# A graph layer with a maximum over neighbours: own products moved into the loop, a reordered opening, five rotating PSUM banks for the picks

## The chip, the cores and the metric

One Trainium2 chip, one of its cores. The metric is the device time of one execution in microseconds (us), median of three runs.

## The reference

6250 nodes with 128 features; 206250 edges sorted by target (`dst`), a self loop for each node among them. For every node the layer takes the maximum over its edges of a linear message, adds the input and normalises the row.

```python
x_i, x_j = x[dst], x[src]
feat = concatenate([x_i, x_j - x_i], axis=-1)          # 256 wide
msg = feat @ W.T + b                                   # W is 128 x 256
out = segment_max(msg, dst, num_segments=6250)
out = where(isfinite(out), out, 0.0)
y = layernorm(x + out, axis=-1)
```

Split W into W1 (for x_i) and W2 (for x_j - x_i): the message is x_i (W1 - W2)' + b + x_j W2'. The first part depends on the target alone (the **own product**), so the maximum is only taken over the rows B = x W2'.

## The kernel before

Node n is written as n = 50 h + l, with h in 0..124 on the partitions (`HI`) and l in 0..49 (`LO`) in the free dimension. Four neighbouring l make a **group**, 13 groups in all, the last with two l. B goes to HBM as `table` and, split into three bf16 parts, stays in SBUF as `parts`. Each node's edges are served in two ways at once.

**Picks.** For each node at most one edge goes into each of the 50 source tiles t by matmul. TensorE makes `dot(n)` (a code product in `p_dot`), ScalarE turns it into a one-hot matrix (`one_hot`), TensorE multiplies the three parts by it (`pick(n)`, three matmuls of 500 columns, L831). Two tiles t make a pair, and VectorE takes a pair's maximum into an accumulator (`gather_max`, L1323). 13 groups x 25 pairs = 325 pairs; `reached` counts them. `p_pair` is two PSUM tensors of two banks each: before an even tile, TensorE waits until VectorE has taken the pair before the last. A group ends with a fold of the accumulator (L1338), a transposition on TensorE (`turn_max`, L841, into its own bank `p_M`) and `take_max` (L1240), which folds the group into M.

**Gathers.** What does not fit goes by indirect DMAs of GpSimd. A block is eight gathers into one of four buffers (`RING`): 50 static blocks (one for each l, 400 gathers, index `stage`), 14 list blocks (112 gathers, index `list_key`), 7 blocks of list ends (50 gathers). There are 71 blocks, in the order static 0 to 30, list 31 to 44, static, ends, static. Block k may be gathered once VectorE has folded block k - 4 (`clear`, semaphore s_folded). VectorE folds a block in `serve`, called from `next_max` when `served * BLOCK_TIME + 7 < reached`. Before block 26 GpSimd reads three windows of the list (L577, `WINDOW_AT`), for which VectorE must have made `look_i` (L1156); VectorE waits for them in `take_list` (L1179), which makes the list's index.

**VectorE's program** sets the order of much of this. It counts edges (L996; ScalarE does half of the later ones, L647), which gives positions `pos_i` for 50 gathers of edge keys (L543); then for each of three pieces of l (0 to 7, 8 to 23, 24 to 49) it sorts keys (`prepare`, which ends in `stage`, L1087) and makes bit codes (`place`, ends L1217), then `make_list`, `take_list` and `place(2)`. In between, `between()` calls one `next_max` each, so the picks go at the pace of VectorE's other work until place(2) has ended. After that `next_max` follows `next_max`. Before place(1) has ended, `reached` can't pass 45.

**End.** After the last pair TensorE transposes x again (L871), makes the own products of each group in f32 (L881 the bias, L884 the product), ScalarE copies between, VectorE adds them (`finish`, L1398 to L1414, and `norm_factors`, L1387), ScalarE scales (L706) and SyncE writes out (L475). `finish` is interleaved with the blocks that are not yet folded. x is loaded a second time for it (L467).

## Time and profile before

| | us |
|---|---|
| median of 3 runs (961.41 to 969.84) | 963.2 |
| the profiled execution, own time | 960.31 |
| its span, first to last instruction | 958.6 |
| VectorE busy | 788.1 |
| TensorE busy (matmul) | 724.3 |
| GpSimd busy | 644.0 |
| ScalarE busy | 535.0 |

A busy GpSimd is not a busy queue: after each gather's recorded time there is a gap of 0.3 us that the profile shows as "issue", in which nothing is waited for. Waits of an engine are put down to the semaphore's releaser. Since each engine works through its own program in order, a wait counts only if the engine has no slack afterwards.

### The profile page before, as it was taken

What the parts mean: (1) busy time and instruction counts of PE and PEld (TensorE: products, weight loads), DVE (VectorE), ACT (ScalarE), POOL (GpSimd) and SP (SyncE); (2) the same over time, 40 slices, a digit from 0 to 9 for tenths busy, and PEclk for the clock granted to TensorE, in tenths of its full rate; (3) what the DMA queues carried; (4) which work ended last, traced back from release to release, by engine and by line L of the source; (5) the groups of instructions that cost most, each with busy time, mean ns of one, the idle gap of its engine ahead of it and who ended that gap; (6) DMA issues with size and microseconds to landing.
All of it is one profiled execution on the core that took longest, in us unless ns stands there. A gap on an engine that the chain in (4) does not pass through costs nothing.

```text
span 958.6 us, 11731 instructions
## 1 busy us (share of the span) xinstructions
PE 724.3 (76%) x3193; PEld 354.2 (37%) x3193; DVE 788.1 (82%) x1425; ACT 535.0 (56%) x892; POOL 644.0 (67%) x648
## 2 busy tenths in 40 slices
PE   3740598946868777777779888887899999978474
PEld 3630234313324333333334343432434444455242
DVE  5669699998999999997997877778676767777676
ACT  2990366633655535444547665666677777762234
POOL 6377777637777777724777777666677777777700
PEclk9775699987999979998999999999999999995555
DMA  8631111101111121101111332223211111452212
GB/s 228 194 91 14 38 50 48 48 18 46 47 47 48 48 47 44 39 20 36 47 48 53 97 97 94 88 90 97 85 50 55 51 50 53 126 114 63 74 49 62
DMA packets 33179, 64.47 MB, mean 67 GB/s; under 512 B 11511, under 2 KB 19378, under 8 KB 32847
## 3 DMA queue, kind: packets, MB, share of 16 engines
q0 software_dynamic: 19824, 38.82, 14.9%
q1 hardware_dynamic: 13287, 24.83, 8.7%
q8 instruction: 31, 0.51, 0.2%
q14 instruction: 37, 0.30, 0.1%
HBM read 49.08 MB, written 15.36 MB: 67 GB/s over the span
## 4 chain that ended last, share of the span: by engine, by line
PE 29%; DVE 24%; issue 7%; POOL 3%; ACT 2%; DMA 0%; DVEq 0%; ACTq 0%; POOLq 0%
PE p_pair L831 19%; DVE mid L1323 8%; PE p_dot L817 5%; DVE mid L1269 4%; POOL mid L556 3%; DVE mid L1250 2%; PE p_turn L805 2%; DVE mid L1127 1%; PE p_pair L884 1%; PE p_pair L881 1%; DVE mid L1129 1%; ACT mid L680 1%; DVE mid L1131 1%; DVE mid L1126 1%; DVE order L1211 0%
## 5 line engine op out<-in xcount | busy, mean ns | idle before, releaser
L831 PE MATMUL p_pair<-mid,parts_sb 126*128 126x500 bf16 (+1 forms) x1950 | 520.8, 378 | 115.9 <-DVE mid L1323 106.5
L680 ACT ACTIVATE mid<-p_dot,code_bias 126x500 bf16<-126x500 f32 (+1 forms) x650 | 428.2, 662 | 303.3 <-PE p_dot L817 302.7
L556 POOL DMA_INDIRECT mid<-table,stage x400 | 419.0, 1048 | 149.5 <-issue 116.4
L1323 DVE TENSOR_TENSOR mid<-mid,p_pair 128x1000 f32<-128x1000 f32 (+1 forms) x312 | 359.7, 1153 | 102.1 <-PE p_pair L831 82.3
L831 PEld LDWEIGHTS p_pair<-mid,parts_sb 126*128 126x128 bf16 x1950 | 157.9, 99 | 380.1 <-ACT mid L680 211.9
L817 PE MATMUL p_dot<-mid,code_w 126*126 126x500 bf16 (+3 forms) x650 | 245.1, 377 | 0.0
L556 POOL DMA_INDIRECT mid<-table,list_key x112 | 107.2, 957 | 42.4 <-issue 32.4
L817 PEld LDWEIGHTS p_dot<-mid,code_w 126*126 126x126 bf16 (+1 forms) x650 | 91.5, 141 | 68.5 <-issue 7.2
L543 POOL DMA_INDIRECT keys_sb<-keys_dram,pos_i x50 | 48.0, 960 | 33.8 <-DVE pos_i L1003 19.0
L1250 DVE TENSOR_TENSOR mid<-mid 125x512 f32<-125x512 f32 x100 | 55.6, 556 | 14.6 <-DMA mid<-table,stage 12.8
L1059 DVE TENSOR_TENSOR order<-order 125x256 int16<-125x256 int16 (+2 forms) x126 | 57.1, 453 | 1.8
L556 POOL DMA_INDIRECT mid<-history,end_idx x50 | 48.0, 960 | 15.2 <-issue 15.2
L1060 DVE TENSOR_TENSOR order<-order 125x256 int16<-125x256 int16 (+2 forms) x126 | 53.9, 428 | 0.0
L805 PE MATMUL p_turn<-ident_bf,big 125*126 125x125 bf16 (+1 forms) x126 | 29.5, 357 | 17.5 <-DVE big L1217 17.5
L1269 DVE SCALAR_TENSOR_TENSOR mid<-mid,cap 128x128 f32<-128x128 f32 x112 | 39.4, 352 | 3.5
L881 PE MATMUL p_pair<-big,one_row 1*125 1x512 f32 (+1 forms) x26 | 25.7, 1090 | 20.2 <-ACT big L712 20.2
L672 ACT CAST mid<-p_turn 126x500 bf16<-126x500 f32 (+3 forms) x39 | 21.5, 552 | 34.3 <-PE p_turn L805 34.3
L805 PEld LDWEIGHTS p_turn<-ident_bf,big 125*126 125x126 bf16 (+1 forms) x126 | 31.4, 319 | 22.3 <-DVE big L1217 17.9
L721 ACT ACTIVATE mid<-mid,eps 125x4 f32<-125x4 f32 (+1 forms) x13 | 3.9, 297 | 56.4 <-DVE mid L1414 56.4
L805 PE MATMUL p_turn<-ident_bf,mid 125*126 125x125 bf16 (+1 forms) x24 | 6.0, 386 | 33.9 <-DVE mid L1217 32.6
L884 PEld LDWEIGHTS p_pair<-big 128*125 128x125 f32 x100 | 22.2, 325 | 18.7 <-issue 18.7
L996 DVE TENSOR_SCALAR_CACHE_REDUCE junk_dve<-mid,thr 125x448 int16<-125x448 int16 (+6 forms) x29 | 19.0, 656 | 9.5 <-DMA mid<-dst_pad,start_i 8.5
(236 smaller groups left out, 530.7 us busy)
## 6 DMA issues: line engine op xcount, KB each, us to landing
history<-mid SPq DMA_DIRECT2D x14, 512.0 KB, 2.7
mid<-table,stage POOLq DMA_INDIRECT x400, 2.5
big<-in_x_dram SPq DMA_DIRECT2D x1, 2800.0 KB
out_dram<-M SPq DMA_DIRECT2D x12, 224.0 KB
big<-in_x_dram SPq DMA_DIRECT2D x3, 672.0 KB
table<-M SPq DMA_DIRECT2D x3, 672.0 KB
mid<-table,list_key POOLq DMA_INDIRECT x112, 2.5
mid<-in_dst_dram SPq DMA_DIRECT2D x1, 1078.0 KB
```

The lines of the kernel that those rows point to most:

```text
L543: pool.indirect_dma_start(out=keys_sb[:, l, :], out_offset=None, in_=keys_dram.rearrange("(e a) -> e a", a=1), in_offset=bass.IndirectOffs ...
L556: pool.indirect_dma_start(out=rows[k % RING][:, u, :], out_offset=None, in_=source, in_offset=bass.IndirectOffsetOnAxis(ap=index, axis=0)) ...
L680: act.activation(hot[n % 4][0:CODES, 0:w], p_dot[n % 2][0:CODES, 0:w], ACT.Relu, bias=code_bias[0:CODES, 0:1]).then_inc(s_hot, 1)
L805: mm = pe.matmul(p_turn[0:(t1 - t0) * BITS, (l - l0) * HI:(l - l0 + 1) * HI], bits_bf[h][0:HI, t0:t1, :, l - PIECES[h][0]].rearrange("p t ...
L817: pe.matmul(p_dot[n % 2][0:CODES, 0:w], code_w[0:(t1 - t0) * BITS, t - t0, :], turned[g % 2][k][0:(t1 - t0) * BITS, 0:w], start=True, stop ...
L831: mm = pe.matmul(p_pair[pair % 2][:, t % 2, 0:w], parts[m][0:CODES, LO - 1 - t, :], hot[n % 4][0:CODES, 0:w], start=(m == 0), stop=(m == 2))
L881: pe.matmul(p_pair[0][0:HI, g % 2, 0:(l1 - l0) * D], one_row[0:1, 0:HI], b_row[0:1, 0:(l1 - l0) * D], start=True, stop=False, skip_group_c ...
L1059: mark(dve.tensor_tensor(z0, a0, a1, ALU.max))
L1060: mark(dve.tensor_tensor(z1, a0, a1, ALU.min))
L1250: chain(dve.tensor_tensor(r[:, 0:n, :], r[:, 0:n, :], r[:, n:2 * n, :], ALU.max))
L1269: dve.scalar_tensor_tensor(out=running[j % 2][:, u, :], in0=earlier, scalar=cap[:, c:c + 1], in1=rows[k % RING][:, u, :], op0=ALU.min, op1 ...
L1323: dve.tensor_tensor(a, a, p_pair[pair % 2][:, :, 0:w], ALU.max).then_inc(s_maxed, 1)
```

## The change

- **Own products.** TensorE makes the own product of a group (`project_own`) from the first transposition of x, which is kept, into the bank `p_turn`: five groups ahead of the loop, the other eight in it, behind tiles t = 24, 30 and 36 of groups 0 to 2. ScalarE copies each to SBUF, SyncE writes it to a new HBM tensor `own`. `make_list` waits for these writes.
- **Finishing.** `finish` is cut into three steps that also run inside `next_max`, at most one in six pairs, for the first four groups; the rest follows after the last pair. Four buffers `x_in`, `own_in` are loaded group by group, each again after the group's output was written. The second transposition and the products at the end are gone.
- **Banks.** `p_ring` has five banks: tile n goes to bank n mod 5 and waits only for the pair with tile n - 5. VectorE still takes pairs, one in five of them as two instructions (its banks are 4 and 0). `p_M` goes: the transpositions at a group's end share `p_turn` with the turned bits and the own products, with waits between them.
- **Opening.** x is loaded in two chunks early and three after the keys were written; positions of piece 0 come out in three steps; code constants and `make_codes` come before the sorting; the positions of piece 2 come after the first sort.
- **Blocks.** BLOCK_TIME 4.9 to 4.5, WINDOW_AT 26 to 30, STATIC_2 36 to 35 (15 static blocks stand at the end instead of 14).

The diff, cut; the vector block moved ahead of the others in the file and is shown where it differs:

```diff
+    FIRST_POS = [(0, 2), (2, 5), (5, 9)]
-    STATIC_1, STATIC_2 = 31, 36
-    WINDOW_AT = 26
+    STATIC_1, STATIC_2 = 31, 35
+    WINDOW_AT = 30
+    PICKS = 5
-    BLOCK_TIME = 4.9
+    OWN_FIRST = 5
+    OWN_AT = (24, 30, 36)
+    FINISH_EARLY = 4
+    FINISH_SLOTS = 4
+    FINISH_GAP = 6
+    BLOCK_TIME = 4.5
+    X_EARLY = 2
-        p_pair = [ps(f"p_pair{i}", [P, 2, 512]) for i in range(2)]
+        p_ring = ps("p_ring", [P, PICKS, 512])
-        p_M = ps("p_M", [P, 512])
+        p_M = p_turn
+        def picked(pair, w):
+            a = 2 * pair % PICKS
+            return [(p_ring[:, a:a + 2, 0:w], 0, 2)] if a + 1 < PICKS else [(p_ring[:, a:a + 1, 0:w], 0, 1),
+                                                                            (p_ring[:, 0:1, 0:w], 1, 2)]
```

VectorE (`first_places` counts piece 0 and gives its positions in three steps; `places` waits for ScalarE's counts of its piece):

```diff
+            first_places()
+            count(1)
+            places(1)
+            count(2)
...
                 sort(h)
+                if h == 0:
+                    places(2)
...
             def make_list():
                 dve.wait_ge(s_falls, 1)
+                for i in range(2):
+                    dve.wait_ge(s_own[i], 16 * len(range(i, GROUPS, 2)))
...
-                a = acc[g % 2][:, :, 0:w]
-                dve.tensor_tensor(a, a, p_pair[pair % 2][:, :, 0:w], ALU.max).then_inc(s_maxed, 1)
+                for rows_of, i, j in picked(pair, w):
+                    a = acc[g % 2][:, i:j, 0:w]
+                    ins = dve.tensor_tensor(a, a, rows_of, ALU.max)
+                ins.then_inc(s_maxed, 1)
...
                 while served[0] * BLOCK_TIME + 7 < reached[0] and can_serve():
                     serve()
+                if reached[0] >= next_finish[0] and finished[0] < FINISH_EARLY and can_finish(finished[0]):
+                    finish_step()
+                    next_finish[0] = reached[0] + FINISH_GAP
...
-            prepare(0)
             make_codes()
+            prepare(0)
...
             for _ in range(LOOKS + 3):
                 between()
+            while served[0] < WINDOW_AT - RING + 1:
+                serve()
             take_list()
...
+            while step[0]:
+                finish_step()
+            summed = finished[0]
+            while summed < GROUPS:
+                if served[0] < BLOCKS:
+                    serve()
+                if can_finish(summed):
+                    finish_sum(summed, 0)
+                    if summed > finished[0]:
+                        norm_factors(summed - 1, 0)
+                    finish_stats(summed, 0)
+                    summed += 1
```

SyncE (the x loads behind the write of the keys, the own products behind the writes of `table`; `load_group` is four DMAs, x and own product of a group):

```diff
+            for c in range(X_EARLY, CHUNKS):
+                load_x(c)
...
+            for g in range(GROUPS):
+                l0, l1 = group_lo(g)
+                sp.wait_ge(s_own_out, g + 1)
+                sp.dma_start(own[:, l0 * D:l1 * D], own_out[g % 2][0:HI, 0:(l1 - l0) * D]).then_inc(s_own[g % 2], 16)
...
+                for g in range(FINISH_SLOTS):
+                    load_group(g)
                 for g in range(GROUPS):
                     l0, l1 = group_lo(g)
                     sp.wait_ge(s_normed, again * LO + l1)
...
+                    if g + FINISH_SLOTS < GROUPS:
+                        load_group(g + FINISH_SLOTS)
```

ScalarE:

```diff
+            for g in range(OWN_FIRST):
+                take_own(g)
...
+                    if own_at(g, t - 3) is not None:
+                        take_own(own_at(g, t - 3))
+                    n = g * LO + t
+                    if (roots, 1) in finish_at and n >= 2 * finish_at[roots, 1] + 5:
+                        take_std(roots, 0)
+                        roots += 1
+                    elif (normed // GROUP, 2) in finish_at and n >= 2 * finish_at[normed // GROUP, 2] + 5:
+                        scale_and_shift(normed, 0)
+                        normed += 1
```

TensorE (the wait on s_turned stands in `turn_max`):

```diff
+            def project_own(g):
+                l0, l1 = group_lo(g)
+                n = l1 - l0
+                pe.matmul(p_turn[0:HI, 0:n * D].rearrange("p (l d) -> p l d", d=D), one_row[0:1, 0:HI],
+                          b_row[0:1, :].unsqueeze(1).to_broadcast([1, n, D]), start=True, stop=False,
+                          skip_group_check=True)
+                for l in range(l0, l1):
+                    mm = pe.matmul(p_turn[0:HI, (l - l0) * D:(l - l0 + 1) * D], xT[:, l, :], wdT,
+                                   start=False, stop=True, skip_group_check=True)
+                mm.then_inc(s_pown, 1)
...
-                if t % 2 == 0 and pair >= 2:
-                    g2, q2 = divmod(pair - 2, PAIRS)
+                if n >= PICKS:
+                    g2, q2 = divmod((n - PICKS) // 2, PAIRS)
...
+                pe.wait_ge(s_turned, min(g + 2, GROUPS) * TURNS)
...
+                    if own_at(g, t) is not None:
+                        pe.wait_ge(s_turned, (g + 1) * TURNS)
+                        if g:
+                            pe.wait_ge(s_taken, g)
+                        pe.wait_ge(s_own_out, own_at(g, t))
+                        project_own(own_at(g, t))
...
-            own_part(0)
```

## Rows read from the trace of the kernel before

**Rows 1.** The page, busy us of each engine, share of the span, instructions

```profile
PE 724.3 (76%) x3193; PEld 354.2 (37%) x3193; DVE 788.1 (82%) x1425; ACT 535.0 (56%) x892; POOL 644.0 (67%) x648
```

**Rows 2.** What GpSimd waited for, whole span: total us, times, longest

```profile
POOL mid L577 <- DVE look_i L1156: 23.3, 1, 23.3
...
POOL mid L556 <- DVE stage L1087: 16.9, 1, 16.9
POOL mid L556 <- DVEq L1273: 16.8, 9, 4.4
...
POOL mid L556 <- DVE M L1256: 7.1, 11, 2.5
```

**Rows 3.** Timeline of GpSimd: start, duration, line, what; idle before it and releaser

```profile
205.31 1.32 POOL L556 DMA_INDIRECT mid<-table,stage  x1 [16.86 <-DVE stage L1087]
...
439.25 0.94 POOL L577 DMA_INDIRECT mid<-rests,look_i  x1 [23.28 <-DVE look_i L1156]
...
910.62 0.94 POOL L556 DMA_INDIRECT mid<-table,stage  x1 [0.30 <-issue]
```

**Rows 4.** GpSimd's gathers in 205.2 to 416 and in 771 to 912: busy, mean ns, idle

```profile
L556 POOL DMA_INDIRECT mid<-table,stage x144 | 163.3, 1134 | 64.2 <-issue 40.8 <-DVE stage L1087 16.9 <-DVE M L1256 6.5
...
L556 POOL DMA_INDIRECT mid<-table,stage x111 | 106.7, 962 | 33.8 <-issue 32.9 <-DVE M L1254 0.9
```

**Rows 5.** Timelines of VectorE and ScalarE in the opening

```profile
30.13 0.49 DVE L996 TENSOR_SCALAR_CACHE_REDUCE junk_dve<-mid,thr 125x257 int16<-125x257 int16 x1 [8.52 <-DMA mid<-dst_pad,start_i]
...
61.16 0.43 DVE L1072 TENSOR_TENSOR order<-slot_no,deg 125x512 int16<-125x512 int16 x1
...
90.17 2.51 DVE L1037 TENSOR_TENSOR code_w<-p_M,turn_mask 126x2268 bf16<-126x2268 f32 x1
...
37.68 0.18 ACT L647 ACTIVATION_READ_ACCUMULATOR mid<-mid,thr_act 125x1 f32 x1
```

**Rows 6.** Windows A:B: us, busy us (instructions) of each engine, PEclk, DMA share, GB/s

```profile
108.00:205.00 97.00, 86.50 (x382) 36.56 (x382) 88.78 (x157) 64.43 (x97) 62.16 (x61) 0.97 0.15 42
...
500.00:700.00 200.00, 172.67 (x770) 78.14 (x771) 149.84 (x220) 127.06 (x193) 140.74 (x148) 0.98 0.27 86
700.00:835.00 135.00, 131.32 (x607) 58.40 (x606) 101.65 (x111) 99.21 (x155) 101.65 (x106) 1.00 0.21 59
```

**Rows 7.** VectorE's groups by form: count, busy us, mean ns, idle before, releasers

```profile
L1323 DVE TENSOR_TENSOR mid<-mid,p_pair 128x1000 f32<-128x1000 f32 x288 | 343.5, 1193 | 95.3 <-PE p_pair L831 75.7 <-ACT mid L688 13.6 <-DVE mid L1269 2.6
...
L1323 DVE TENSOR_TENSOR mid<-mid,p_pair 128x500 f32<-128x500 f32 x24 | 16.2, 674 | 6.8 <-PE p_pair L831 6.6
```

**Rows 8.** Timeline of TensorE: eight product matmuls early, a bias matmul at the end

```profile
25.68 1.04 PE L764 MATMUL p_dot<-mid,big 128*125 128x128 f32 x8
...
920.18 2.06 PE L881 MATMUL p_pair<-big,one_row 1*125 1x512 f32 x2 [5.03 <-ACT big L712]
```

**Rows 9.** Timeline of VectorE around the list

```profile
438.30 0.17 DVE L1156 TENSOR_SCALAR look_i<-look 128x3 int32<-128x3 f32 x1
...
452.89 0.27 DVE L1179 CUSTOM_DVE_ANT_0 mid<-mid 128x224 uint16<-128x224 uint16 x1
```

**Rows 10.** Timeline of VectorE from the last pair to its end

```profile
864.18 0.68 DVE L1323 TENSOR_TENSOR mid<-mid,p_pair 128x500 f32<-128x500 f32 x1 [0.49 <-PE p_pair L831]
...
865.88 0.42 DVE L1240 TENSOR_TENSOR M<-M,p_M 125x256 f32<-125x256 f32 x1 [0.58 <-PE p_M L841]
...
913.17 1.15 DVE L1250 TENSOR_TENSOR mid<-mid 125x512 f32<-125x512 f32 x2 [3.77 <-DMA mid<-table,stage]
...
919.25 0.65 DVE L1398 TENSOR_TENSOR M<-M,p_pair 125x512 f32<-125x512 f32 x1
...
924.35 0.69 DVE L1398 TENSOR_TENSOR M<-M,p_pair 125x512 f32<-125x512 f32 x1 [0.81 <-PE p_pair L884]
...
947.60 0.39 DVE L1398 TENSOR_TENSOR M<-M,p_pair 125x256 f32<-125x256 f32 x1
...
951.08 0.14 DVE L1430 TENSOR_SCALAR unsorted_i<-p_turn 1x1 int32<-1x1 f32 x1
```

More of the change, by code:

```diff
@@ L143, in build @@
         wdT = carve(big, 50688, [D])
-        b_row = carve(big, 29696, [GROUP * D])
         minus_bf = carve(mid, 57088, [P], BF16)
-        xT_end = [carve(big, 32768 + i * 2048, [GROUP * HI]) for i in range(2)]
+        x_in = [carve(big, 29696 + i * 4096, [GROUP, D]) for i in range(FINISH_SLOTS)]
+        own_in = [carve(big, 31744 + i * 4096, [GROUP, D]) for i in range(FINISH_SLOTS)]
         dst_hi = carve(mid, 0, [SPAN_HI], I32)
@@ L164, in build @@
         running = [carve(mid, 16384 + i * SLOTS * D * 4, [SLOTS, D]) for i in range(2)]
+        own_out = [carve(mid, 45056 + i * 2048, [GROUP * D]) for i in range(2)]
         hot = [carve(mid, 26624 + i * 1024, [GROUP * HI], BF16) for i in range(4)]
@@ L282, in build @@
         s_x = [sem(f"s_x{c}") for c in range(CHUNKS)]
-        s_x_again = sem("s_x_again")
+        s_finish_in = [sem(f"s_finish_in{i}") for i in range(FINISH_SLOTS)]
         s_w = sem("s_w")
@@ L307, in build @@
         s_B = sem("s_B")
-        s_pA = sem("s_pA")
-        s_pxT_end = sem("s_pxT_end")
-        s_xT_end = sem("s_xT_end")
+        s_pown = sem("s_pown")
+        s_own_out = sem("s_own_out")
+        s_own = [sem(f"s_own{i}") for i in range(2)]
         s_table = [sem(f"s_table{c}") for c in range(CHUNKS)]
@@ L989, in _, with count_dve @@
             dve.tensor_tensor(keys16, tile_f, src_f, ALU.add).then_inc(s_keys16, 1)
-            def count_dve(h):
-                l0, l1 = PIECES[h]
-                for l in range(l0 + 1, l1 + 1):
-                    if l not in ACT_LO:
+            def count_dve(l0, l1):
+                for l in range(l0, l1):
+                    if l and l not in ACT_LO:
                         at, to = max(PER_LO * l - NEAR, 0), PER_LO * l + NEAR
@@ L1313, in take_max @@
                 dve.wait_ge(s_taken, g + 1)
+                taken[0] = g + 1
             def gather_max(g, q):
@@ L1321, in gather_max, with can_finish @@
                 dve.wait_ge(s_tile, 2 * pair + 2)
-                a = acc[g % 2][:, :, 0:w]
-                dve.tensor_tensor(a, a, p_pair[pair % 2][:, :, 0:w], ALU.max).then_inc(s_maxed, 1)
+                for rows_of, i, j in picked(pair, w):
+                    a = acc[g % 2][:, i:j, 0:w]
+                    ins = dve.tensor_tensor(a, a, rows_of, ALU.max)
+                ins.then_inc(s_maxed, 1)
+            finished, step, next_finish, taken = [0], [0], [0], [0]
+            def can_finish(g):
+                if g == GROUPS:
+                    return False
+                l1 = group_lo(g)[1]
+                last = max(k for k in range(BLOCKS) if not is_list(k) and not is_ends(k) and static_lo(k) < l1)
+                return taken[0] > g and served[0] > max(last, BLOCK_ENDS + (l1 - 1) // SLOTS)
@@ new lines, in finish_stats, with norm_factors @@
+            def finish_stats(g, again):
+                l0, l1 = group_lo(g)
+                rows_in = x_in[g % FINISH_SLOTS]
+                for l in range(l0, l1):
+                    s = dve.bn_stats(stats[0:HI, l, :], rows_in[0:HI, l - l0, :])
+                chain(s)
+                for l in range(l0, l1):
+                    s = dve.bn_aggr(mean_var[0:HI, l, :], stats[0:HI, l, :])
+                s.then_inc(s_var, 1)
+            def norm_factors(g, again):
+                l0, l1 = group_lo(g)
+                dve.wait_ge(s_std, again * GROUPS + g + 1)
+                chain(dve.reciprocal(rstd[0:HI, l0:l1], std[0:HI, l0:l1]))
+                dve.scalar_tensor_tensor(out=shift[0:HI, l0:l1], in0=mean_var[0:HI, l0:l1, 0], scalar=-1.0,
+                                         in1=rstd[0:HI, l0:l1], op0=ALU.mult, op1=ALU.mult).then_inc(s_shift, 1)
@@ L1325, in _, with finish_step @@
+            def finish_step():
+                g = finished[0]
+                finish_at[g, step[0]] = reached[0]
+                if step[0] == 0:
+                    finish_sum(g, 0)
+                elif step[0] == 1:
+                    finish_stats(g, 0)
+                else:
+                    norm_factors(g, 0)
+                    finished[0] += 1
+                step[0] = (step[0] + 1) % 3
             reached = [0]
```

1058 lines of the change are left out of this document (523 added, 535 removed).

## The prediction, made before the changed kernel was run

> **What bounds the kernel now.** The page comes first: VectorE is busy 82% of the span and TensorE 76%, GpSimd 67% [rows 1]. That seems to make GpSimd the least of three, but its page share leaves out the 0.3 us between two gathers. So I next read what GpSimd waited for [rows 2]: real waits, on VectorE alone, come to 23.3 + 16.9 + 16.8 + 7.1 = 64 us, and the rest of its idle time is that issue gap. Then its timeline [rows 3]: its last gather starts at 910.62 us, 46 us after the last pair of the picks, which VectorE takes at 864.18 [rows 10]. So GpSimd's queue of 616 gathers, at 1.25 us or more each, is a chain of its own, and it outlasts the picks.
>
> A gather costs two prices [rows 4]: 1134 ns + 0.3 = 1.43 us while VectorE sorts and lists (11.5 us for a block of eight), 962 ns + 0.3 = 1.26 us (10.05 a block) while it only takes pairs and folds. The picks have two prices too. From 500 on VectorE has no other program; before that `between()` sets their pace. At full rate, 700 to 835, TensorE is busy 131 of 135 us and makes 607 matmuls, eight to a pair: 76 pairs, 1.78 us each; the list stage before it gives 770 / 8 = 96 pairs in 200 us, 2.08 each [rows 6].
>
> The tail is the third thing. Behind the last block VectorE folds (from 913.17), and the finishing of groups runs on from 919.25 to 951.2; the rest of the span, 7.4 us, is the last scaling and the last output [rows 10]. Some of that tail is TensorE's own products, since VectorE waits 0.81 us for one of them there [rows 10]. The finishing itself is VectorE's: 919.25 to 924.35 less that 0.81 is 4.3 us a group.
>
> **What the change does to VectorE's front.** Counting starts at 30.13 after 8.5 us of waiting for a gather that shares the DMA queues with x [rows 5]. Three of five x chunks now come later, so it lands sooner. I bound that gain by 0 and the 8.5 us of the wait, and it matters little: the next thing late is ScalarE's counts of piece 1, which end at 37.9 [rows 5] and don't move. From there: 13 counts of piece 2 at 0.72 us each (0.49 us in the first row, 0.68 at full width, plus its read) 9.5, positions 0.4, `make_codes` 2.5 [rows 5], so the first sort starts at 50.5 instead of 61.16. With the code taken out of the later place (2.5) and `places(2)` put in (0.8), everything behind is 12 us early. If ScalarE were held up by the late x chunks, this would shrink; the bounds are 4 and 12, and I take 12.
>
> **Own products.** One costs eight product matmuls, 1.04 us at the full clock, and a bias matmul, half of 2.06 us, the latter read at half the clock [rows 8]: 2.0 us. Five of them ahead of the loop lie in TensorE's idle time before the bits are ready. Six more fall into groups 0 and 1, where TensorE was already busy 86.5 of 97 us [rows 6]: 12.3 us of work into 10.5 us of gaps. I bound the delay by 2 and 12 us and take 4, since the ring fills some of those gaps. What is late then is `stage` of piece 1. Two more in group 2 lie where VectorE's sorting sets the pace: nothing. The nine split pairs by then cost VectorE about 0.15 each (two of 0.67 against one of 1.19 [rows 7]): 1 us. So `stage` comes at 205.3 - 12 + 4 + 1 = 198.
>
> **GpSimd's chain.** Block 8 starts at 198. Twenty-two blocks follow up to the window reads, which now stand ahead of block 30: 22 x 11.5 = 253, so 451. By then `look_i` is long there: 438.5 [rows 9] - 12 + 4 + 2.5 for splits + 4 for two blocks folded more = 437. The wait of 23.3 us goes whole, and with it the folding waits of this stretch, as BLOCK_TIME 4.5 folds two blocks more by then. The windows take 3.8: 455. Now the other side of the handoff: VectorE gets to `take_list` 14.4 us after `look_i` [rows 9], at 451, and waits there until the windows land at 457. So VectorE's own lead of 12 us is spent at this point: it goes on at 457 where before it went on at 452.9.
>
> Blocks 30 to 34 run beside place(2), 5 x 11.5 = 58: 513. List blocks need folds four behind, and VectorE folds block 31 only when `reached` passes 146.5, a few us after that. The bounds of these waits are 0 and 16.8 + 7.1 [rows 2]; I take 3, because the 4.5 pairs of a block take 9.4 us at 2.08 and a block of gathers 10.05, so folding gains on gathering. 516. Left are 10 list blocks, 4 static, 50 ends and 15 static: 282 gathers x 1.26 = 355. The last gather ends at **871** instead of 911.6.
>
> **Picks and folds at the end.** 70 x 4.5 + 7 = 322: all 71 blocks are now folded inside the loop, the last behind pair 323 of 325. So the loop can't end before GpSimd. The picks' own chain: 864.9 before, + 4 for the later `take_list`, less 0 to 12 us that a deeper ring spares in the list stage (TensorE 173 of 200 us busy there, against 131 of 135 later [rows 6]). That would be 857 to 869, and GpSimd's 871 is later. So the ring's gain is worth about nothing here: what hides it is GpSimd's chain, and if that cover goes it is worth 12 us.
>
> From 871: landing 1.6 (910.62 + 0.94 to 913.17 [rows 3, 10]), fold 1.9 (two halvings 1.15 [rows 10] and two or three short operations), two waiting pairs and the accumulator 1.8, transposition and `take_max` 1.4 (864.86 to 866.3 [rows 10]): 878. Then nine groups are left: eight at 4.3 are 34, the last 3.6 (947.60 to 951.22), then 7.4 [rows 10]. Span **923**. The profiled execution had 960.31 for 958.6 and the median is 2.9 above that, so 4.6 on top: 927. The choices above lean to the late side for the own products and the folds, so I say **925**.
>
> Two costs I put at nothing. Four groups' finishing in the loop, 17 us of VectorE, lies where it is busy 102 of 135 us [rows 6]. The reloads of `x_in` have 17 us (four groups) for a scaling, six DMA issues and a landing.
>
> A rule that speaks against this, first by the row. Gathers are slower by 172 ns each in the stretch where VectorE sorts [rows 4]. The Trainium skill, GPSIMD Engine Reference (Specifications), says that GpSimd shares its SBUF interfaces with VectorE and contends with instructions that have two SBUF inputs. By that rule more folding and finishing beside gathers costs more; at 172 ns for all 282 late gathers the sum would be 48 us higher. The row of the late stretch, with folds in it, doesn't show that.
>
> **Rivals.**
> - *The picks set the end.* If the ring saves nothing and folds and finishes stall TensorE for their whole length, the picks end at 869 + 6 blocks x 1.9 + 4 x 4.3 = 897, the span is 897 + 1.4 + 37.6 + 7.4 = 944, the time 949. For it: TensorE has under 4 us idle in 135. Against: VectorE has 33 idle there, and five banks hold more than two pairs of work.
> - *GpSimd runs freer.* Own products hidden whole, no folding wait, then the picks' floor of 857: 857 + 46.4 = 903, the time 908.
> - *Not faster (the other side).* Nine finishes, 38 us, now stand behind the last block, where before most lay between blocks. From the last gather's end to the span's end I count 52 us; before it was 47. So with the last gather at 911.6 as before the span is 964, 968 in time, and above 916 it is slower by over 1%. Mechanism: gathers beside folds and finishes get the dear price. The point is 40 us in 565 gathers, 72 ns each. For it: the 172 ns exist. Against: the late rows.
> - *The clock falls.* The picks run at 2.4 GHz (granted 1.00) in the late stretch and 0.98 in the list stage in spite of its waits [rows 6]. If TensorE, waiting for GpSimd's blocks, drops to 1.2 GHz, a pair costs up to 3.5 us and 4.5 pairs 16 us, above the 10.05 of a block; over 20 of the last blocks that is 120 us, and the time over 1000. The Trainium skill, TensorE: Matmul & The Clock Gate (A second HAM failure mode: psum-queue depth-cycling), tells of such a fall when picks cycle through PSUM banks with small gaps; by it this change would be slower. The granted clock of 0.98 with gaps is against it.
> - *The ring does nothing* even in its place, as VectorE still frees banks by pairs: the forecast stays, since it carries no gain of it.
>
> **How the numbers follow.** Forecast with its terms' spread (908 to 940) 0.52; freer GpSimd (900 to 908) 0.17; picks set the end (940 to 953) 0.17; not faster by gathers 0.10, half of it within 1%; clock 0.04. The range that leaves out under 2 in 10: 900 to 952. A measurement of this kernel can tell about 1%, so faster means under 953.6, slower above 972.8: faster 0.85, same 0.07, slower 0.08.
>
> **What would show it.** Right: GpSimd has no wait on `look_i`; its wait on `stage` ends near 198; VectorE waits for the windows near 451 to 457; the last gather ends near 871; behind it TensorE has only one group's transposition, and nine finishes of 4.3 us run without a gap. Wrong: waits of GpSimd on folds over 10 us, a mean gather above 1 us after 520, VectorE waiting for `x_in` at the end, a granted clock under 0.9 after 520, or a last pair well behind the last fold.

## The result, and the profile after

The changed kernel takes 929.15 us (median of 4 runs, 928.41 to 930.65), against 962.31 us for the kernel before beside it; the ratio is 0.964, 95% interval 0.959 to 0.970. Its profiled execution has a span of 927.6 us, where before had 958.6. The forecast was 925 in a range of 900 to 952.

The page's first part, busy time of each engine, share of the span, instructions [rows 1]:

```profile
PE 698.0 (75%) x3143; PEld 337.9 (36%) x3143; DVE 792.9 (85%) x1490; ACT 532.5 (57%) x892; POOL 644.7 (70%) x648
```

GpSimd is as busy as before (644.7 us against 644.0), VectorE 5 us more, TensorE 26 less. As neither VectorE nor GpSimd has less to do, the 31 us of span are waits of theirs. What GpSimd waited for [rows 2], in total us, times, longest:

```profile
POOL mid L1194 <- DVE stage L614: 15.5, 1, 15.5
POOL mid L1194 <- DVE M L785: 14.4, 9, 4.4
...
POOL keys_sb L1181 <- DVE pos_i L525: 8.6, 2, 5.3
POOL keys_sb L1181 <- DMA keys_dram<-mid: 7.9, 1, 7.9
```

The 23.3 us on `look_i` are gone, and so are the 16.8 us on the folding of lists; the waits for folds of static blocks have grown from 7.1 to 14.4 us (the row on L785). GpSimd's timeline [rows 3]:

```profile
201.44 0.95 POOL L1194 DMA_INDIRECT mid<-table,stage  x1 [15.54 <-DVE stage L614]
...
450.20 0.94 POOL L1215 DMA_INDIRECT mid<-rests,look_i  x1 [0.30 <-issue]
...
458.00 0.94 POOL L1194 DMA_INDIRECT mid<-table,stage  x1 [4.36 <-DVE M L785]
...
508.24 0.95 POOL L1194 DMA_INDIRECT mid<-table,list_key  x1 [2.70 <-DVE M L785]
...
875.00 0.94 POOL L1194 DMA_INDIRECT mid<-table,stage  x1 [0.30 <-issue]
```

The second piece starts 3.9 us earlier than before, the window reads wait for nothing, and the last gather ends 35.6 us earlier, at 875.94. Behind it come 51.7 us in place of 47.0. VectorE's timeline, from the first sort [rows 5] over the list [rows 9] to the end [rows 10]:

```profile
50.51 0.42 DVE L596 TENSOR_TENSOR order<-slot_no,deg 125x512 int16<-125x512 int16 x1
...
106.23 1.20 DVE L854 TENSOR_TENSOR mid<-mid,p_ring 128x1000 f32<-128x1000 f32 x1 [11.22 <-PE p_ring L1504]
...
213.04 1.22 DVE L779 TENSOR_TENSOR mid<-mid 125x512 f32<-125x512 f32 x2 [7.34 <-DMA mid<-table,stage]
...
445.75 0.39 DVE L685 TENSOR_SCALAR look_i<-look 128x3 int32<-128x3 f32 x1
...
458.64 0.27 DVE L708 CUSTOM_DVE_ANT_0 mid<-mid 128x224 uint16<-128x224 uint16 x1
...
878.38 1.15 DVE L779 TENSOR_TENSOR mid<-mid 125x512 f32<-125x512 f32 x2 [3.67 <-DMA mid<-table,stage]
...
880.10 1.38 DVE L854 TENSOR_TENSOR mid<-mid,p_ring 128x500 f32<-128x500 f32 x2
...
883.27 0.69 DVE L878 TENSOR_TENSOR M<-M,big 125x512 f32<-125x512 f32 x1
...
887.35 0.66 DVE L878 TENSOR_TENSOR M<-M,big 125x512 f32<-125x512 f32 x1
...
921.20 0.14 DVE L997 TENSOR_SCALAR unsorted_i<-p_turn 1x1 int32<-1x1 f32 x1
```

One row is new, the wait of 7.34 us at 213: VectorE folds block 8, the first gather block of the second piece, before its rows have landed. And the windows [rows 6]:

```profile
108.00:205.00 97.00, 92.14 (x416) 40.71 (x415) 91.56 (x172) 61.63 (x95) 63.48 (x61) 1.00 0.21 58
500.00:700.00 200.00, 182.35 (x824) 81.60 (x822) 170.99 (x272) 136.58 (x207) 150.37 (x156) 1.00 0.33 99
700.00:835.00 135.00, 126.24 (x566) 56.41 (x566) 110.96 (x175) 98.00 (x166) 102.76 (x106) 0.97 0.28 75
835.00:876.00 41.00, 27.89 (x178) 19.32 (x178) 22.31 (x44) 19.86 (x43) 31.14 (x33) 0.83 0.20 54
876.00:927.00 51.00, 1.17 (x6) 0.61 (x4) 39.96 (x140) 15.75 (x43) 0.00 (x0) 0.54 0.31 90
```

In 500 to 700 TensorE makes 824 matmuls where it made 770. Behind 876 it has next to nothing left to do (1.17 us).

### The profile page after: what moved, and what is told of

It reads as the page before. It is cut to its first block and busy times, and to the rows that moved or that the text cites. A ratio compares the mean times of both kernels' runs of the same rounds, so it can differ in the third digit from the quotient of the medians.

```text
span 927.6 us, 12097 instructions
## 1 busy us (share of the span) xinstructions
PE 698.0 (75%) x3143; PEld 337.9 (36%) x3143; DVE 792.9 (85%) x1490; ACT 532.5 (57%) x892; POOL 644.7 (70%) x648
## 5 line engine op out<-in xcount | busy, mean ns | idle before, releaser
L1504 PE MATMUL p_ring<-mid,parts_sb 126*128 126x500 bf16 (+1 forms) x1950 | 518.4, 376 | 114.9 <-DVE mid L854 104.7
L1194 POOL DMA_INDIRECT mid<-table,stage x400 | 413.8, 1035 | 143.9 <-issue 119.2
L854 DVE TENSOR_TENSOR mid<-mid,p_ring 128x1000 f32<-128x1000 f32 (+1 forms) x377 | 363.7, 979 | 74.6 <-PE p_ring L1504 63.7
L1504 PEld LDWEIGHTS p_ring<-mid,parts_sb 126*128 126x128 bf16 x1950 | 157.8, 99 | 376.1 <-ACT mid L1318 213.8
L1194 POOL DMA_INDIRECT mid<-table,list_key x112 | 110.7, 989 | 39.0 <-issue 32.9
L779 DVE TENSOR_TENSOR mid<-mid 125x512 f32<-125x512 f32 x100 | 55.8, 558 | 23.9 <-DMA mid<-table,stage 22.1
L1310 ACT CAST mid<-p_turn 126x500 bf16<-126x500 f32 (+3 forms) x39 | 21.6, 553 | 3.7 <-PE p_turn L1478 3.7
L1415 PE MATMUL p_ring<-mid,big 128*125 128x128 f32 x52 | 10.1, 351 | 16.9 <-ACT big L1260 16.9
L1344 ACT ACTIVATE M<-big,mid 125x128 f32<-125x128 f32 x50 | 21.7, 482 | 0.0
L1456 PEld LDWEIGHTS p_turn<-big 128*125 128x125 f32 x100 | 16.0, 242 | 13.2 <-issue 13.2
L1452 PE MATMUL p_turn<-b_row,one_row 1*125 1x512 f32 (+1 forms) x26 | 18.7, 808 | 2.8 <-ACT mid L1333 2.8
```

What stands on the lines that cost most here:

```text
L779: chain(dve.tensor_tensor(r[:, 0:n, :], r[:, 0:n, :], r[:, n:2 * n, :], ALU.max))
L854: ins = dve.tensor_tensor(a, a, rows_of, ALU.max)
L1194: pool.indirect_dma_start(out=rows[k % RING][:, u, :], out_offset=None, in_=source, in_offset=bass.IndirectOffsetOnAxis(ap=index, axis=0)) ...
L1344: act.activation(M[0:HI, l, :], x_in[g % FINISH_SLOTS][0:HI, l % GROUP, :], ACT.Identity, scale=rstd[0:HI, l:l + 1], bias=shift[0:HI, l:l ...
L1504: mm = pe.matmul(p_ring[:, n % PICKS, 0:w], parts[m][0:CODES, LO - 1 - t, :], hot[n % 4][0:CODES, 0:w], start=(m == 0), stop=(m == 2))
```

## The experiments

Two numbers describe each run: where the last gather ends, and how much of the span lies behind it. The last column is the timed median. `WINDOW_AT` counts gather blocks: 26 means that the windows are read ahead of block 26. Where an expectation on record says pair 26 or pair 30, the block is meant.

| kernel | last pair ends | last gather ends | behind it | time |
|---|---|---|---|---|
| before | 864.9 | 911.6 | 47.0 | 962.3 to 963.3 |
| changed | 881.5 | 875.9 | 51.7 | 929.2 |
| r1, windows before block 26 | 910.6 | 905.1 | 52.5 | 957.8 |
| r2, four banks | 907.1 | 900.6 | 53.9 | 952.8 |
| r3, block planned at 4.9 | 872.8 | 919.6 | 26.7 | 948.3 |
| r13, 26 and 4.9 | 850.4 | 897.0 | 27.5 | 926.4 |
| r4, before with 30 | 889.6 | 936.7 | 45.8 | 984.4 |
| r5, before with 30 and 4.5 | 896.7 | 892.0 | 78.7 | 972.0 |
| r6, block 8 folded later | 875.3 | 870.5 | 51.3 | 923.1 |
| r7, four own products first | 879.1 | 874.3 | 51.7 | 930.6 |
| r8, eight groups finished early | 882.5 | 876.4 | 34.7 | 913.8 |
| r10, x loaded first | 883.1 | 878.3 | 51.2 | 932.0 |
| r12, four banks, 4.2 | 898.1 | 867.2 | 78.5 | 947.3 |
| r11, r6 and nine groups early | 880.0 | 871.7 | 34.6 | 908.3 |

### The windows back at block 26

```diff
-    WINDOW_AT = 30
+    WINDOW_AT = 26
```

> The changed kernel with WINDOW_AT back at 26. Theory (GpSimd's chain of gathers sets the end): GpSimd gets to the window reads near 405 us and waits there for look_i, which comes at 446, so a wait of about 41 us comes back; it lands four blocks behind where it was, less the some 10 us of folding waits that it then has no more. Last gather near 904 instead of 876, time about 957. Rival (the picks set the end, GpSimd has slack): a GpSimd late by 28 us costs at most 18, time 929 to 947.

Measured: 957.77 us (956.09 to 960.70), 0.995 of before [0.993, 0.997]. GpSimd's waits, in total us, times, longest:

```profile
POOL mid L1215 <- DVE look_i L685: 43.2, 1, 43.2
```

GpSimd stands 43 us in front of the window reads, the last gather is 29.2 us later, and so is the end (28.6 us). This is what the theory expected (904 and 957): with a block planned at 4.5, GpSimd's chain sets the end of the changed kernel, and the tail behind it keeps its length (52.5 us against 51.7).

### Four banks in place of five

```diff
-    PICKS = 5
+    PICKS = 4
```

(In this run and in r12 ScalarE's copy of a group's first pair also takes its banks by `PICKS`, since with four banks a group no longer starts at bank 0 each time.)

> The changed kernel with four banks for the picks instead of five, so that each tile waits for the pair before the last, and no pair is split. Theory (the ring is hidden behind GpSimd's chain from 520 us on): only its share in the stretch of groups 0 and 1 counts, where TensorE is full; stage of piece 1 comes 3 to 6 us later and the time is 929 to 935. Rival (the ring carries the gain, since TensorE waited 115 us for VectorE before): 940 or more.

Measured: 952.81 us, 0.990 of before [0.987, 0.993]. I had expected 929 to 935, so this is a miss of 18 us and more; the rival (940 or more) held. It concerns the part of the change that I had costed at nothing. GpSimd's and VectorE's waits:

```profile
POOL mid L1193 <- DVE stage L613: 20.2, 1, 20.2
POOL mid L1193 <- DVEq L801: 16.5, 11, 3.8
POOL mid L1193 <- DVE M L784: 15.9, 10, 5.7
...
POOL mid L1193 <- DVE M L768: 3.7, 2, 3.4
...
DVE mid L853 <- PE p_ring L1503: 104.1, 106, 9.7
```

With the fifth bank VectorE waited 63.7 us for picks, without it 104.1. It then reaches everything later: `stage` of the second piece by 5.7 us, and in the list stage the folds, so that GpSimd waits again for them (16.5 us on L801, as the 16.8 of [rows 2]). The later start (5.7 us) and the longer waits (16.2 us on L801, 1.5 on L784, 3.7 on L768) come to 27 us; the last gather is 24.7 us later. Of the 40 us more that VectorE waits for picks, 27 lie in 520 to 835, where folds and finishes stand between the pairs, and 7 in 108 to 460, where it mostly sorts.

### A block planned at 4.9 again, alone

```diff
-    BLOCK_TIME = 4.5
+    BLOCK_TIME = 4.9
```

> The changed kernel with BLOCK_TIME 4.9 again. Two effects against each other. VectorE folds block 31 at pair 159 instead of 147, so GpSimd waits some 21 us before block 35 and its last gather ends near 898 instead of 876. But six blocks are then left behind the last pair, and finishes lie between them, so that only three finishes (12 us) instead of nine (38 us) stand behind the last block. Sum: about 925. Rival (the tail behind the last gather stays 52 us): 950.

Measured: 948.32 us, 0.985 [0.981, 0.989]. My own number failed by 23 us. The rival's 950 came close, but by luck: its tail of 52 us isn't there (26.7), and the last gather is at 919.6 where I had it near 898. The waits that took the place, VectorE's first and then GpSimd's:

```profile
DVE mid L708 <- DMA mid<-rests,look_i: 21.5, 1, 21.5
```

```profile
509.71 0.94 POOL L1194 DMA_INDIRECT mid<-table,list_key  x1 [27.48 <-DVE M L785]
```

VectorE stands in `take_list` until the windows land. With 4.9 a fold that GpSimd needs is due only behind it (`take_list` runs from 471.79, the fold comes at 507.49), so GpSimd then stands 27.5 us for VectorE. Ahead of that, folds that come late put the window reads at 466.83, 16.6 us later than in the changed kernel. The last gather is 43.6 us later. But the time behind it is 26.7 us in place of 51.7: the last blocks are folded behind the last pair, and groups are finished while GpSimd still gathers.

### The kernel before, windows before block 30

```diff
-    WINDOW_AT = 26
+    WINDOW_AT = 30
```

(In this and the next run `serve()` is also called until the folds that block 30 needs have been issued.)

> The kernel before with WINDOW_AT 30 alone (and the folding loop ahead of take_list that this needs). Theory: GpSimd's wait of 23.3 us for look_i goes and comes back as a wait for folds, because at BLOCK_TIME 4.9 block 31 is folded near 543 us and block 35 can't be gathered earlier, where before it started at 540. Time within 1% of 962. Rival (each wait of GpSimd is worth its length): 23 us less, about 940.

Measured: 984.41 us, 1.024 [1.019, 1.028]: neither number. The first theory had the mechanism, a wait for folds in place of the one for `look_i`, but not its size. The same pair of waits as in r3, 21.6 us of VectorE for the windows and then 28.2 of GpSimd for a fold:

```profile
POOL mid L556 <- DVE M L1256: 52.9, 17, 28.2
POOL mid L556 <- DVEq L1273: 22.2, 12, 3.1
...
DVE mid L1179 <- DMA mid<-rests,look_i: 21.6, 1, 21.6
```

Moving the windows removed a wait of 23.3 us and made one of 28.2 in front of block 31. But the two rows of GpSimd's waits for folds come to 75.1 us, where these and `look_i` came to 47.2 before [rows 2], and the last gather is 25.1 us later.

### The kernel before with both numbers

```diff
-    WINDOW_AT = 26
+    WINDOW_AT = 30
...
-    BLOCK_TIME = 4.9
+    BLOCK_TIME = 4.5
```

> The kernel before with both of its planner's numbers as in the changed one: windows read after pair 30 in place of 26, and a gather block planned at 4.5 us in place of 4.9 (a piece is placed as late as that allows). TensorE still keeps all its own products behind the last pair and its picks still alternate over two pairs of banks. Theory A (the two numbers free GpSimd, but not the end): GpSimd's last gather at 880 to 890, in place of 911.6, yet the own products stay behind TensorE's last pick, 13 of about 4.8 us, so that the end moves little: 948 to 962 us. Rival B (GpSimd's chain alone sets the end): the last gather comes some 30 us earlier and the whole end with it, about 930 us. Rival C (without the five banks GpSimd waits for the list blocks' folding here as with four banks in the changed kernel): last gather at 900 or later, 955 to 970 us.

Measured: 971.98 us, 1.008 [1.005, 1.011]. The last gather is 19.5 us earlier than before, at 892.0, and the end of the span 12 us later (9 us in the medians). Rival B falls. The last gather lies between those of A (880 to 890) and C (900 or later), and the time 2 us above the range of C and 10 above that of A. Both mechanisms show: the own products behind the last pick (A), and waits for the list blocks' folding (C, 12.0 us; 16.5 in r2). VectorE's and GpSimd's waits, and the first finish:

```profile
DVE M L1399 <- PE p_pair L884: 10.6, 12, 5.3
...
POOL mid L556 <- DVEq L1273: 12.0, 8, 3.7
```

```profile
903.76 0.69 DVE L1399 TENSOR_TENSOR M<-M,p_pair 125x512 f32<-125x512 f32 x1 [5.34 <-PE p_pair L884]
```

Now all 13 groups are finished behind the last gather, from 903.76 on, where before five were finished ahead of it.

### Block 8 folded later

```diff
+                if piece_of(lo) == 1 and placed[0] < 2:
+                    return False
```

in `can_serve`, in the changed kernel.

> The changed kernel, with VectorE kept from folding gather block 8 (the first one of the second piece) until two blocks of that piece have been placed: the wait of 7.34 us for block 8's rows at 205.7 falls away. Theory A: that wait is what made look_i end at 446 in place of 437; look_i comes back to about 439, the list blocks' gathers start 3 to 7 us earlier and the end with them: 922 to 928 us. Rival B: the windows, read at 450, and not look_i, hold the list blocks' gathers, and the wait costs nothing: look_i is earlier but GpSimd's last gather stays at 875 to 876 and the time within 2 us of 929.

Measured: 923.12 us (921.40 to 924.86), 0.958 [0.955, 0.960], 6 us better than the changed kernel.

```profile
437.31 0.32 DVE L685 TENSOR_SCALAR look_i<-look 128x3 int32<-128x3 f32 x1
```

```profile
POOL mid L1196 <- DVE M L785: 6.7, 6, 2.7
```

`look_i` comes at 437.3, the time that I had predicted for the change (437), though the second piece's gathers start at 200.31 and not at 198. The windows are read at 446.68 in place of 450.20, GpSimd's waits for folds fall from 14.4 to 6.7 us, and the last gather is 5.5 us earlier. Theory A holds: the wait for block 8 was the cause.

### Four own products ahead of the first pair

```diff
-    OWN_FIRST = 5
+    OWN_FIRST = 4
```

> The changed kernel with four own products ahead of the first pair in place of five; the fifth follows in the loop over the pairs. Theory A: each of the five costs 4.7 us at the lower of TensorE's clocks and the last one delays the first pair; the first pair comes 3 to 5 us earlier, the second piece's rows are written at about 198 in place of 201.2, and the end comes with them: 925 to 927 us. Rival B: TensorE, which is busy 97% of the time up to the stage, does the fifth in that same stretch, and the stage doesn't move: within 1 us of 929.

Measured: 930.59 us (927.75 to 932.15), 0.965 [0.963, 0.968]: no difference from 929.15 can be told. The first pair starts 2.8 us earlier, as A wanted:

```profile
103.39 1.20 DVE L854 TENSOR_TENSOR mid<-mid,p_ring 128x1000 f32<-128x1000 f32 x1 [8.05 <-PE p_ring L1504]
```

```profile
200.46 0.95 POOL L1194 DMA_INDIRECT mid<-table,stage  x1 [14.40 <-DVE stage L614]
```

but the second piece only 1.0 us earlier, and at the end no gain can be told: rival B's mechanism, as TensorE, busy 92.1 of the 97 us from 108 to 205 in the changed kernel, has to do the fifth product there.

### Eight groups finished early

```diff
-    FINISH_EARLY = 4
+    FINISH_EARLY = 8
...
-    FINISH_GAP = 6
+    FINISH_GAP = 4
```

> The changed kernel with eight groups in place of four finished inside the loop over the pairs (one every four pairs in place of every six), so that four fewer stand behind the last pair. Theory A (the tail behind the last pair is VectorE's and ScalarE's finishing, 4.34 us a group): 17 us leave the tail; VectorE was idle for 22 us waiting for rows near the end, so that at most 10 us come back as later folding: 912 to 922 us. Rival B (VectorE is full up to the last gather and pays for it all before the end, by folding later and so gathering later): 927 to 932 us.

Measured: 913.75 us (911.74 to 915.22), 0.948 [0.945, 0.951]. The last gather stays (876.4), and 17.0 us are gone behind it, four groups of 4.3: theory A. The window of 700 to 835:

```profile
700.00:835.00 135.00, 124.69 (x574) 55.47 (x572) 120.42 (x209) 102.00 (x176) 103.20 (x105) 1.00 0.32 86
```

VectorE is busy 120 us there in place of 111, GpSimd makes 105 instructions in place of 106: the late stretch had room for it.

### All of x loaded first

```diff
-    X_EARLY = 2
+    X_EARLY = CHUNKS
```

> The changed kernel with all five chunks of x loaded first, as before the change (there the DMA of keys_dram and of dst_all stand behind them on SP's queue). Theory A: x's later chunks are what held VectorE's first waits (8.5 us at 30 before, 0.8 us after) and GpSimd's key gathers (36.4 before, 25.4 after), but ScalarE's counts and the moved make_codes set the start of the first sort, so it moves by 0 to 3 us only: 929 to 932 us. Rival B: the order of the loads carries most of the front's 12 us; the first sort starts near 60, the second piece's rows are written at 207 to 212 in place of 201.2, and the time is 936 to 942 us.

Measured: 932.0 us (930.71 to 933.76), 0.968 [0.965, 0.971]: 3 us, the edge of A's range. VectorE's first wait is back, with nearly its old length [rows 5]:

```profile
DVE junk_dve L505 <- DMA mid<-dst_pad,start_i: 8.2, 1, 8.2
```

The first sort starts at 55.0 in place of 50.5, more than A allowed (0 to 3), but the second piece only 1.8 us later (203.22). So of the 10.7 us by which the first sort is earlier than before, the order of the loads carries 4.5; the other 6.2 stand without it, and by subtraction belong to the remaining edits of the opening, which weren't tried one by one.

### Four banks, with folds that are never late

```diff
-    PICKS = 5
+    PICKS = 4
...
-    BLOCK_TIME = 4.5
+    BLOCK_TIME = 4.2
...
+                if piece_of(lo) == 1 and placed[0] < 2:
+                    return False
```

> The changed kernel with picks rotating over four banks in place of five (952.8 us by itself), with block 8 folded later (worth 6 us by itself), and with a gather block planned at 4.2 us in place of 4.5, so that each fold comes up to 0.3 x its block number pairs' time earlier. Theory A (the fifth bank's 24 us are folds that came too late for GpSimd, because the pairs, by whose count folding is released, ran slower; releasing them after fewer pairs mends it): GpSimd's waits for folds behind 520 shrink from about 17 us to under 5 and the time comes to 930 to 940 us. Rival B (with four banks the pairs and folds together are slower than the gathers, whatever releases the folds): 943 us or more, with the last pairs behind the last fold.

Measured: 947.3 us, 0.984 [0.981, 0.986]: rival B. GpSimd waits for almost no fold any more (0.9 us on L784) and its last gather ends at 867.2, the earliest of all. But the pairs go on until 898:

```profile
868.77 1.15 DVE L778 TENSOR_TENSOR mid<-mid 125x512 f32<-125x512 f32 x2 [1.54 <-DMA mid<-table,stage]
...
897.41 0.68 DVE L855 TENSOR_TENSOR mid<-mid,p_ring 128x500 f32<-128x500 f32 x1 [0.49 <-PE p_ring L1505]
```

VectorE hardly waited for rows here (5.7 us in six), so 898, or 892 less these, is what the picks and folds need by themselves with four banks. In r6, with five, the last pair ends at 875.3 although VectorE waited 15.6 us for rows, 4.96, 2.59, 4.85 and 2.54 of them in the last four folds: less these it would be about 860. By this estimate the fifth bank is worth some 33 us of the picks' own chain; GpSimd's gathers, which then hold the picks, leave 24 of them (947.3 less 923.1). The two runs differ in the planned block too (4.2 against 4.5), and r6 wasn't run with 4.2; r2 against the changed kernel differs in the banks alone, and gives 23.7. The groups of VectorE's pairs in 520 to 700 show where, r12's and then r6's (count, busy, mean ns, idle before and releaser):

```profile
L855 DVE TENSOR_TENSOR mid<-mid,p_ring 128x1000 f32<-128x1000 f32 x74 | 88.5, 1196 | 41.4 <-PE p_ring L1505 38.9 <-DVE mid L797 1.7 <-ACT mid L1327 0.3
```

```profile
L856 DVE TENSOR_TENSOR mid<-mid,p_ring 128x1000 f32<-128x1000 f32 x67 | 80.1, 1195 | 17.6 <-PE p_ring L1506 15.0 <-ACT mid L1328 1.1 <-DVE mid L798 0.6
L856 DVE TENSOR_TENSOR mid<-mid,p_ring 128x500 f32<-128x500 f32 x36 | 22.7, 671 | 5.9 <-PE p_ring L1506 5.0 <-DVE mid L798 0.4
```

74 pairs against 85 (67 whole and 36 halves) in the same 180 us; 41 us of idle time ahead of them against 23.5.

### The winners together

r6's two lines, and:

```diff
-    FINISH_EARLY = 4
+    FINISH_EARLY = 9
...
-    FINISH_GAP = 6
+    FINISH_GAP = 4
```

> The changed kernel with both winners together, and one step further: block 8 is not folded until two blocks of the second piece are placed (923 us by itself), and nine groups in place of four are finished inside the loop, one each four pairs (eight gave 914 by itself). Theory A (the two gains lie at different places, one ahead of the list stage, the other behind the last gather, and add): 929 - 6 - 15 - 0 to 4 for the ninth: 903 to 908 us. Rival B (a ninth group isn't folded in time inside the loop, or VectorE now sets the pace at the end so that the earlier gathers gain nothing): 911 to 914 us.

Measured: 908.3 us (906.39 to 910.89), 0.944 of before [0.941, 0.946], the fastest version. The gains of r6 and r8 add (929.2 - 6.0 - 15.4 = 907.8); the time lies 0.3 us above A's range. The ninth group brings nothing, as the tail is 34.6 us with it and was 34.7 without: it is finished inside the loop, but behind the last gather, which ends at 871.69.

```profile
876.49 0.68 DVE L880 TENSOR_TENSOR M<-M,big 125x512 f32<-125x512 f32 x1
```

### The changed kernel with both of its old numbers

```diff
-    WINDOW_AT = 30
+    WINDOW_AT = 26
...
-    BLOCK_TIME = 4.5
+    BLOCK_TIME = 4.9
```

> The changed kernel with both planner's numbers as before the change: windows read after pair 26 in place of 30 and a gather block planned at 4.9 us in place of 4.5 (by itself the first gave 957.8 us and the second 948.3). Own products, opening, finishing inside the loop and the five banks stay. Theory A (GpSimd's chain sets the end and both numbers only place its waits; it waits the some 43 us for look_i either way, and folds are no longer late for gathers that are late themselves): the two losses overlap, 955 to 962 us, about as the kernel before. Rival B (each loses in its own place, as late folds hold the list blocks' gathers whenever these start): the losses of 28.6 and 19 add to 972 to 978 us. Either way it tells what the new structure is worth with the old numbers, beside the old structure with the new numbers, which gave 972.

(STATIC_2 stays 35.) Measured: 926.44 us (925.71 to 926.79), 0.962 of before [0.959, 0.966]. Both theories fall, by 28 us and more. What was said of A's wait is half right: GpSimd waits 23.4 us for `look_i`, not 43, as it comes to the windows 9.7 us later than in r1 (waits for folds) and `look_i` is there 10.1 us earlier.

```profile
POOL mid L1215 <- DVE look_i L685: 23.4, 1, 23.4
```

At 4.9 block 8 isn't due early, so VectorE writes `look_i` 11.0 us earlier (434.79) than in the changed kernel. The windows are read at 435.74, before VectorE stands in `take_list`, so that the pair of waits of r3 and r4 doesn't arise. The last gather ends at 897.0, 21 us later than in the changed kernel. And the tail is 24 us shorter, as its timeline shows:

```profile
849.67 0.68 DVE L854 TENSOR_TENSOR mid<-mid,p_ring 128x500 f32<-128x500 f32 x1 [0.41 <-PE p_ring L1504]
...
898.75 1.15 DVE L779 TENSOR_TENSOR mid<-mid 125x512 f32<-125x512 f32 x2 [3.94 <-DMA mid<-table,stage]
...
900.66 0.69 DVE L878 TENSOR_TENSOR M<-M,big 125x512 f32<-125x512 f32 x1
```

The pairs are through at 850, and from there to the last rows VectorE finishes groups between six folds. Old and new numbers give nearly the same time in the new kernel (0.962 and 0.964 of before, with intervals that overlap), by different ways.

## Why the prediction was right, and where it was not

**The sum.** Predicted 923 of span, measured 927.6. The terms: last gather at 871 against 875.9, and 52 us behind it against 51.7. From span to time I added 4.6 us and took 2 off again; it was 1.6. So the distance to 925 is 4 us, but the terms below missed by more, and partly cancelled: that the number is this close is partly luck.

**GpSimd's chain, piece by piece.** The second piece starts 3.4 us later than forecast (201.4 against 198), and the windows are nevertheless read 0.8 us earlier (450.2 against 451), though 3.3 us of waits for folds lie between: the gathers up to 416 took a mean of 1097 ns and not the 1134 of [rows 4].

```profile
L1194 POOL DMA_INDIRECT mid<-table,stage x152 | 166.7, 1097 | 46.4 <-issue 45.8 <-DVE M L785 0.6
```

Then block 35 starts at 518.35 (516 predicted), and the last 282 gathers take 357.6 us (355).

**The front: the first sort right, the own products too cheap.** The first sort was put at 50.5 and starts at 50.51, and VectorE comes to the first pair 12.0 us earlier than before (95.0 against 107.0), as forecast. But I let the five own products ahead of the loop lie in idle time, at no cost, and they take more than that room: TensorE does them from 70.85 to 94 at 4.7 us each (its granted clock is 0.52 in 70 to 94, the lower level of 1.2 GHz; bias 2.07 and eight product matmuls 2.07 us), where I had 2.0 us, the price at the higher clock. The first pair waits 11.22 us and starts 8.5 us earlier than before in place of 12. I had `stage` at 198 and it is 201.2, 3 us late. r7 shows that moving one of the five doesn't change that; TensorE is busy 92.1 of 97 us.

**`look_i` at 437: wrong by 9 us, and the cause is a step that I left out.** I counted the folds that a smaller BLOCK_TIME adds, but not when they come due: block 8 is due after pair 43, right behind `stage`, when its gathers have just begun, and VectorE waits 7.34 us for it. r6 takes that wait away and has `look_i` at 437.3. As its second piece starts 2 us later than forecast, the exact 437 is partly luck.

**The windows: right, and narrower than it looked.** Read at 450.2 (451 predicted) without a wait. VectorE's own wait in front of `take_list`, which I had from 451 to 457, didn't come, as it was itself late (458.64).

**Waits for folds: 3 us predicted, 14.4 measured** (nine waits, all by 508), inside my bounds of 0 to 23.9. r6 takes 7.7 of it away. Behind 520 there are none, and 962 ns + 0.3 hold as the pace of the late stretch. I had named waits over 10 us as a sign of being wrong. The sign came, and what it cost stayed small: without 7.7 us of these waits the time is 6 us less (r6).

**The ring: the step that failed.** "The ring's gain is worth about nothing here ... if that cover goes, it is worth 12 us." It is worth 23.7 us of time (r2), and by the estimate above 33 us of the picks' own chain. Two errors made it small. I took its worth from TensorE's idle time in the list stage of before (27 us, of which "0 to 12"), though VectorE's waits for picks shrink along the whole loop, by 17.6 us in 520 to 700, 9.0 in 700 to 835 and 7.1 in 108 to 460 (r2 against the changed kernel). That this is so because TensorE stops with two pairs of banks filled while VectorE folds or finishes, and VectorE waits for it afterwards, fits these numbers, but folds and finishes weren't tried apart. And I put the picks' chain at 857 to 869 from before's 864.9, without the six more folds, four finishes and eight own products that the change puts into it; the folds and finishes were in my rival "the picks set the end" (897 for the last pair, 949 in time). r12, with four banks, is that rival, at 898.1 and 947.3; it differs from the changed kernel in the planned block and the late fold of block 8 too. So GpSimd's chain does not hide a slower ring, though I had said that it would: with four banks it is either held by late folds itself (r2), or it ends 31 us ahead of the last pair (r12).

**The planner's numbers: right sum, wrong credit.** I gave most of the gain to the window reads' move (the wait of 23.3 us gone whole). It did go. But r13 shows that the new kernel has nearly the same time with the old numbers, and r5 and r4 show that the old kernel loses 9 us with both new ones (r5) and 21 with one of them (r4). The 40 us that I expected from earlier gathers, less 5 of a longer tail, are 35.6 less 4.7 in this form, and 14.6 plus 19.5 in that of r13. So what made the kernel faster is the rest of the change: own products and four finishes inside the loop, the opening, and the fifth bank, which is worth 23.7 us where all else is as in the changed kernel (r2), of the 33 us in all. How the rest divides among the first three wasn't measured one by one (for the opening there is r10 alone): the own products can't stand behind the last pair in the new kernel, since `big` is taken by then.

**The tail: right in length.** Nine finishes of 4.3 us without a gap, 6.3 us behind VectorE's last instruction where I had 7.4, together 51.7 behind the last gather; SP's reloads never held VectorE there. Of before I had said that most finishes lay between the blocks: five of 13 did, and eight stood behind the last gather.

**Rivals.** The dear gather price (172 ns more) didn't spread: in 771 to 876 a gather has a mean of 962 ns, as in [rows 4], and in r8, with VectorE busy 86.0 us there in place of 75.4, it is 971. The Trainium skill (GPSIMD Engine Reference, Specifications) has the two engines contend for SBUF where VectorE's instructions have two SBUF inputs; here a VectorE busier by a seventh, with folding and finishing, cost a gather 9 ns. The clock didn't fall with the ring either: 1.00 in 500 to 700 and 0.97 in 700 to 835, in spite of rotating over five banks, so that the fall that the Trainium skill tells of (TensorE: Matmul & The Clock Gate, A second HAM failure mode: psum-queue depth-cycling) doesn't show here. It is 0.83 in 835 to 876, below the 0.9 that I had named as a sign of being wrong. There VectorE waits for rows and TensorE for VectorE, and the kernel before, without the ring, has 0.89 in the same window.

## What to carry to other kernels

Ask of a deeper buffer what its consumer does between two takes, not how idle the producer is in one window: the fifth bank saved waits in every stage of the loop, most where folds and finishes stand between the picks. A count by which a plan releases work (the windows before block 30, a block each 4.5 pairs) must be moved with its partner, since moving either back alone cost 19 to 29 us here and both together nothing. Judge a stage that ends last by two numbers, where it ends and what is left behind it: work moved from behind it to beside it (here the finishing of groups, 17 us for four) shortens the end without touching the stage.

## What I had not expected

The two numbers of the planner make a nearly pure interaction: 929.2 (30, 4.5), 926.4 (26, 4.9), 957.8 (26, 4.5), 948.3 (30, 4.9). With 26 and 4.5 the gathers end late (905.1) and the long tail stays (52.5); with 30 and 4.9 the tail is short (26.7), but GpSimd's late window reads and its wait of 27.5 us put the last gather at 919.6. Open, since it wasn't tried: whether r13 would gain from more early finishes as the changed kernel did.
